# Ten entries of a step order, moved by 0.2 to 2 slots, in a two-block attention kernel

**Profiler page.** One profiled execution on the slowest core, in us unless ns is written; L12 is line 12 of the kernel. 1 busy time (PEld: TensorE's weight loads), 2 busy tenths in 40 slices (PEclk: granted clock), 3 DMA queues, 4 the chain that ended last, 5 costly groups with the idle time before them and its releaser, 6 DMA issues.

```text
span 876.0 us, 17757 instructions
## 1 busy us (share of the span) xinstructions
PE 777.3 (89%) x6664; PEld 430.1 (49%) x6664; DVE 584.7 (67%) x1225; ACT 525.9 (60%) x1068; POOL 262.3 (30%) x292
## 2 busy tenths in 40 slices
PE   4779898989879888999989898999988999999996
PEld 2334444544434333545545454545555776656653
DVE  7475667657776677576666667676726667787772
ACT  3225566556545556666767666766675665666563
POOL 5542555554343221021221313121222322111111
PEclk9668999999989989999999999999999999999999
DMA  5463333423333121111121211010133324444410
GB/s 127 116 156 88 106 106 83 129 94 88 102 100 97 45 61 25 30 46 47 36 57 36 58 36 57 22 39 1 53 102 89 112 76 125 125 126 128 131 32 16
DMA packets 65741, 67.97 MB, mean 78 GB/s; under 512 B 16084, under 2 KB 59736, under 8 KB 63928
## 3 DMA queue, kind: packets, MB, share of 16 engines
q1 hardware_dynamic: 65128, 66.53, 27.5%
q10 hardware_dynamic: 528, 0.31, 0.1%
HBM read 46.61 MB, written 19.78 MB: 76 GB/s over the span
## 4 chain that ended last, share of the span: by engine, by line
PE 66%; DVE 22%; issue 5%; ACT 4%; DMA 1%; SPq 1%; POOL 1%; ACTq 0%; POOLq 0%
DVE neg_max L1261 14%; PE o_bank L1025 14%; PE mx_bank L971 11%; PE misc L911 9%; PE st_bank L1000 9%; PE misc L806 4%; PE misc L813 3%; PE misc L866 3%; PE misc L919 3%; PE misc L832 2%; PE misc L799 2%; DVE rest L1237 2%; ACT probs L1182 2%; PE misc L888 2%; DVE ctx_sb L1323 1%
## 5 line engine op out<-in xcount | busy, mean ns | idle before, releaser
L1261 DVE TENSOR_REDUCE neg_max<-mx_bank 128x1 f32<-128x512 f32 (+3 forms) x640 | 411.2, 682 | 168.0 <-PE mx_bank L971 166.2
L1182 ACT ACTIVATE probs<-st_bank 128x512 f32<-128x512 f32 (+1 forms) x672 | 357.1, 569 | 191.5 <-PE st_bank L1000 190.1
L971 PE MATMUL mx_bank<-k_rows,q_rows 48*128 48x256 bf16 (+2 forms) x768 | 182.4, 349 | 36.6 <-DVE neg_max L1261 29.3
L1025 PE MATMUL o_bank<-probs,v_rows 128*32 128x256 f32 (+2 forms) x2688 | 176.9, 379 | 1.2 <-ACT probs L1182 1.0
L1000 PE MATMUL st_bank<-q_rows,k_rows 50*128 50x256 bf16 (+1 forms) x1216 | 148.6, 278 | 10.2 <-ACT probs L1182 9.5
L971 PEld LDWEIGHTS mx_bank<-k_rows,q_rows 48*128 48x128 bf16 (+1 forms) x768 | 49.5, 96 | 122.1 <-DVE neg_max L1261 94.2
L1000 PEld LDWEIGHTS st_bank<-q_rows,k_rows 50*128 50x128 bf16 (+1 forms) x1216 | 58.2, 98 | 98.4 <-issue 53.0
L1025 PEld LDWEIGHTS o_bank<-probs,v_rows 128*32 128x32 f32 (+1 forms) x2688 | 72.7, 110 | 66.3 <-issue 32.5
L911 PE MATMUL misc<-hT,w_ff 128*128 128x256 f32 x320 | 80.5, 395 | 4.6 <-ACT hT L1077 4.3
L911 PEld LDWEIGHTS misc<-hT,w_ff 128*128 128x128 f32 x320 | 58.9, 193 | 20.1 <-issue 6.4
L1393 POOL TENSOR_TENSOR ff_buf<-ff_buf 128x1280 f32<-128x1280 f32 x8 | 23.2, 2898 | 131.1 <-DVE ff_buf L1252 131.1
(11 more groups left out here) (129 smaller groups left out, 940.0 us busy)
## 6 DMA issues: line engine op xcount, KB each, us to landing
ctx_scr<-ff_buf SPq DMA_DIRECT2D x16, 384.0 KB, 3.5
k_rows<-ctx_scr SPq DMA_DIRECT2D x16, 240.0 KB
k_rows<-ctx_scr SPq DMA_DIRECT2D x24, 160.0 KB
kc_rows<-xT_scr SPq DMA_DIRECT2D x48, 80.0 KB
k_rows<-ctx_scr SPq DMA_DIRECT2D x8, 480.0 KB
qk_parts<-cakv_scr SPq DMA_DIRECT2D x8, 480.0 KB, 4.1
qk_scr<-qk_parts SPq DMA_DIRECT2D x16, 192.0 KB, 3.2
k_rows<-ctx_scr SPq DMA_DIRECT2D x8, 320.0 KB
```

The lines of the kernel that those rows point to most:

```text
L971: last = nc.tensor.matmul(mx_bank[no % MX_BANKS][0:n_q, r * f.nk:(r + 1) * f.nk], q_of(f, b)[row:row + f.rows, slot, q0:q0 + n_q], k_of(f, ...
L1025: last = nc.tensor.matmul(o_bank[HW * k:HW * (k + 1), half_of * f.nq:(half_of + 1) * f.nq], v_tile(f, b, kt, ks, GH * g + k), probs[0:ks, ...
L1182: nc.scalar.activation(probs[:, u % P_RING, k, 0:2 * f.nq], bank[:, 0:2 * f.nq], ACT.Exp, scale=f.scale).then_inc(exp_done, 1)
L1261: nc.vector.tensor_reduce(neg_max[c % 2][0:f.n_q, col:col + f.per_bank], mx_bank[no % MX_BANKS][0:f.n_q, 0:f.per_bank * f.nk].rearrange("p ...
```

**Timings so far.**

- median of 3 runs: 878.69 us (877.29 to 882.16)
- the profiled execution: 877.78 us, span of its records 876.0 us
- TensorE busy: 777.3 us (89%)
- VectorE busy: 584.7 us (67%)
- ScalarE busy: 525.9 us (60%)
- GpSimd busy: 262.3 us (30%)
- chain that ended last: TensorE 66%, VectorE 22%, issue 5%, ScalarE 4%

**Computes.**

```python
# first block, 20 heads of 8
h1 = _ln(x, n1_g, n1_b)
x = _attn(h1, h1, q1, k1, v1, o1_w, o1_b, 20) + x
h2 = _ln(x, n2_g, n2_b)
x = _attn(h2, context, q2, k2, v2, o2_w, o2_b, 20) + x
h3 = _ln(x, n3_g, n3_b)
a, g = jnp.split(h3 @ ff_w1 + ff_b1, 2, axis=-1)
x = a * jax.nn.gelu(g, approximate=False) @ ff_w2 + ff_b2 + x
# second block, 8 heads of 20; ca is the last 4 context tokens, enc the rest
residual = x
hs = _mha(x @ Wq, enc @ Wk, enc @ Wv)
ca_q1 = jnp.einsum('btc,th->bch', ca, Wq_ca)[:, indices, :]
ca_hs1 = _mha(ca_q1, residual, residual)
ca_hs2 = _mha(ca_hs1 @ Wq, ca @ Wk_ca, ca @ Wv_ca)
return (hs + ca_hs2) @ Wout + b_out + residual
```

**Modification.** Ten numbers of the table of places differ. `out` and `q` are the output projection and the query projection that follow a self attention; `lnT2`, `ffg` and `ffa` are the transpose of the third layernorm, the gate half and the value half of the feed-forward, after a cross attention; `xT` and `qt` are the transpose of the block's result and the text attention's query projection; `rows_cam` is a load; `cam2_5` is the last sum of the small attention on VectorE; `fin` is the last projection of a batch. The steps that are placed relative to one of these (the emptying of its bank, a layernorm's statistics, a store) move with it. The instructions and their sizes are the same.

```diff
     "outT": 6.5,
-    "out": 8.7,
+    "out": 9.2,
     "lnT1": 15.5,
-    "q": 19.6,
+    "q": 19.8,
     "outTc": 6.5,
     "outc": 8.7,
-    "lnT2": 15.5,
-    "ffg": 17.5,
+    "lnT2": 15,
+    "ffg": 17,
     "ffg_by": 2.4,
-    "ffa": 24.9,
+    "ffa": 25.4,
     "ffa_by": -0.99,
     "gelu": 24.3,
     "gate": 31,
     "ff2": 34.5,
     "ff2_by": 1,
-    "xT": 40,
-    "qt": 42.5,
-    "rows_cam": 36,
+    "xT": 40.3,
+    "qt": 44.5,
+    "rows_cam": 34.5,
...
-    "cam2_5": 25.3,
+    "cam2_5": 26.3,
     "hsumT": 8.3,
-    "fin": 13.7,
+    "fin": 11.7,
```

**Estimate beforehand.** The prediction took TensorE as the bound, with only its idle time able to change. It summed 4.8 us (cross attentions) and 2.1 us (last blocks) to about 7 us saved: 872 us, 80% between 862 and 881.

**Effect.** Faster: a run takes 1.2% less time than it did.

The changed kernel takes 868.64 us (median of 4 runs, 866.31 to 871.46) against 878.98 us for the kernel before (median of 4 runs): the ratio is 0.988, with a 95% interval of 0.9838 to 0.9921, which is some 10 us. The profiled execution took 869.31 us, its records span 866.6 us; TensorE is busy for 773.8 us (89%), VectorE for 587.7 us (68%).

The account below looks back on a forecast made before the run.

Parts of the forecast that it names:

- TensorE sets the pace: Whole kernel: TensorE busy 50.40, 55.97 and 55.36 of 60 us in the three stages; only its idle time can change.
- the layernorm's transpose fills the gap in front of a maximum: Cross batch: the transpose, half a slot earlier, fills the maximum pass's 0.56 us wait; part of 0.6 us saved per batch.
- the gate's gap shrinks: Cross batch: the gate's 0.56 us wait for ScalarE's hT shrinks as its producer starts sooner; part of the same 0.6 us.
- the query projection behind the turn of the attention's output helps: Cross batch: the 1.95 us query projection, moved behind the output's turning, covers VectorE's division; counted within the 0.6 us.
- The value projection: Cross batches: no gain counted; moved later, it could hold its bank longer and make the next output projection wait for VectorE.
- the moves among the self attentions are even: Self attentions: the output and query projection moves were taken as even, with no gain or loss.
- the small attention's later sum gives 0.3 us in each of seven last batches: Last blocks: with the 1.27 us sum one slot later, some maximum reductions free their banks first; 2.1 us in all.
- the last projection: Last projection of a batch: its move was taken as free.
- The strongest way to the other side: Cross batches: 0.7 us more wait in each of eight, no gap closed, gives 884 us; slower had chance 0.13.
- the 4.8 us counted for the cross attentions: Cross attentions: 0.6 of 1.12 us of waits saved per batch, over eight batches.

**Why the prediction was right in sign and size, and where its sum was wrong.**

The forecast was 872 us; the change measured 868.64 us, 10 us below the 879 us of before, where some 7 us were forecast. The main cause of the gain is the order of steps around waits that return in each batch. The period of a batch is the time from ScalarE's copy of one finished attention's output to the next such copy.

In a cross batch the transpose of the third layernorm now stands ahead of a pair of maximum matmuls that waited 0.56 us for their bank, and two blocks of the value projection stand together. With transpose, gate and value moved and nothing else the cross period was 46.96 instead of 47.94 us and the whole time's ratio 0.9899 (0.9859 to 0.9939). From the tenth to the sixteenth attention, where the granted clock was 1.00 before and after, the change took 280.63 instead of 285.10 us: 4.5 us.

In a self batch VectorE now empties a PSUM bank before it waits for the output projection, and TensorE's wait for that bank falls from 1.18 to 0.32 us in each of three batches. With the output and query projection moved and nothing else the ratio was 0.9921 (0.9893 to 0.9948), some 7 us. Only 2.6 us of it are these three waits, and one other batch gives 2.5 us back; how the rest comes about is shown only in part (below).

With these five entries moved and nothing else the kernel took 866.26 us, ratio 0.9844 (0.9811 to 0.9877): they are the whole gain.

- **That TensorE sets the pace, and that only its idle time can change.** Right in the main. No instruction went away. Of the 9.4 us by which the profiled span is shorter, TensorE's idle time makes 5.9; its busy time, which the forecast held fixed, fell by 3.5 us (777.3 to 773.8).
- **That the layernorm's transpose fills the gap in front of a maximum, and the gate's gap shrinks.** Right in mechanism. The forecast counted 0.6 us per cross batch for transpose, gate and query projection together; the transpose alone gave 0.61 us (period 47.33 us), and transpose and gate together 0.69 us (47.25 us). That the number was met so closely is luck in part, since one of its three sources gave nothing.
- **That the query projection behind the turn of the attention's output helps.** Wrong. Alone it left the cross period at 47.97 us and the time at ratio 1.0018 (0.9988 to 1.0048). The forecast looked at the wait that the projection would cover, not at the one that it covered already: without it, a maximum matmul waits 0.61 us for VectorE at its old place.
- **The value projection.** The forecast gave it no gain and named it as a risk. Half a slot later, with transpose and gate moved as well, it gave 0.3 us per cross batch: two blocks of f32 matmuls came to stand together, and the same matmuls took 4.35 instead of 4.65 us.
- **That the moves among the self attentions are even.** This is the step that failed by most. They were priced at zero without a row of the self stage's waits, although TensorE was idle the longest there (10 us in 60). In three batches the period fell by 0.86 us each. In a fourth the same entries cost: VectorE does maxima first, the output projection waits 2.26 us for its bank, and the period grows from 33.06 to 35.54 us; the granted clock in the 9 us around that wait was 0.84, where the kernel before had 1.00. What remains lies in the late self attentions and the start of the cross attentions, where the granted clock falls to 0.50, its lower level of 1.2 GHz, in short stretches. With the two entries alone, the time from the first attention to the tenth was 294.68 us, against 298.81 us in the kernel before, at the same mean granted clock of 0.96; four other kernels that left the self attentions as they were took 299.4 to 301.9 us at 0.95. So about 4 us go with the order and not with a higher mean clock. The rest may go with the length of the low stretches, which differs between profiles of the same order: one self period took 31.40 us in the profile of the kernel before and 34.24 to 34.42 us in the other four. In one of these the granted clock was 0.50 from 259 to 267 us, after TensorE had been busy for 1.69 of the 4 us ahead of that; in the kernel before it was 0.50 from 259 to 263 us, after 2.78 of the 4 us ahead. With the new order this period took 31.40 us once and 28.6 to 28.7 us twice. Whether the order makes the low stretches shorter, or chance did, is open.
- **That the small attention's later sum gives 0.3 us in each of seven last batches.** Too high: the stage from the sixteenth attention to the last took 193.16 us before and 193.19 us after. Five of the later periods gained 0.19 us each, but one lost 2.2 us (21.74 to 23.92 us) to a wait of TensorE for VectorE. With the query projection moved alone that period took 22.67 us, so 0.9 us of the loss come with it. The sum and the last projection were not run alone.
- **The strongest way to the other side, one more 0.7 us wait in each cross batch by later projections that hold their banks.** It did not come: the quiet cross batches of the changed kernel (those at a granted clock of 1.00) show a wait of 0.25 us ahead of the output projection, for ScalarE, where it was 0.31 us before, and each is 0.95 us shorter. The 0.7 us stood on no row.

The total was near partly by luck. The 2.1 us counted for the last blocks gave nothing, the 4.8 us counted for the cross attentions came out near (4.5 us over six of the eight) but in part from other steps than those named, and the self stage, left at zero, brought more than the 2.1 us that the last blocks lacked.

**What to carry to other kernels.**

In an engine that works its list in order, look at what stands behind a long wait: if that step frees what the pacing engine needs, exchange the two, even though neither is costly (0.86 us a batch here, in three batches, for the order of two VectorE instructions; in a fourth batch the same two moves cost 2.5 us, so look at every batch). Before a filler is moved into a gap, ask which gap it fills now. A schedule that repeats can be measured by its period between two marks in one profile, which shows 0.1 us a batch, where the whole times of the same kernel differ by several us.

**What the runs showed of the hardware.**

A small cast on VectorE, typically 0.17 us, took 1.44 us in one batch of the second block in the changed kernel. The timelines of VectorE, GpSimd and TensorE there:

```profile
721.66 1.44 DVE L1273 CAST m_parts<-neg_max 128x8 bf16<-128x8 f32 x1
...
720.69 1.15 POOL L1399 TENSOR_TENSOR q_parts<-rest,q_parts 80x512 bf16<-80x512 f32 x1
721.80 1.27 POOL L1413 TENSOR_TENSOR w_qk<-qk_parts,cam_e 96x640 f32<-96x640 f32 x1
...
723.63 0.27 PE L983 MATMUL misc<-ident_bf,m_parts 128*8 128x128 bf16 x2 [2.22 <-DVE m_parts L1274]
```

The cast ends at 723.10 us, with the second of two GpSimd instructions that follow each other (723.07 us), and TensorE waits 2.22 us in all for the step after it. The granted clock was 1.00 until this wait ended, and 0.78 on the mean from 721.80 to 726.80 us. The same 1.44 us cast stands in the kernel with the query projection moved alone, whose split on GpSimd moves with it; the same batch without that move has a cast of 0.26 us. It is not new: the kernel before has a cast of 1.42 us at 633.62 us and one of 0.82 us at 679.05 us, which end 0.04 and 0.02 us behind a GpSimd memset, and neither kernel with the moved projection has these two. So the move takes the clash from one place to another. The Trainium skill (SBUF — State Buffer, "Who interferes with whom") says that VectorE and GpSimd share a pair of SBUF ports, that a cast can take it, and that whoever issues first holds it for its whole instruction, with the other blocked. By that rule the cast waits for GpSimd, and the two ends, 0.03 us apart, agree; that a second GpSimd instruction, begun 0.14 us behind the cast, went ahead of it is more than the rule says. GpSimd's times in a profile are rough, so 0.14 us is not much to rest on.

Alternating types on TensorE has a price without a wait on record. In the cross attentions a block of four bf16 score matmuls is mostly followed by the next start after 0.22 to 0.23 us where a bf16 block follows (487.49 to 487.71 us with the query projection moved alone) and after 0.31 to 0.33 us, at places 0.4 to 0.5, where an f32 block follows (511.55 to 511.87 us with transpose and gate alone). A block of eight f32 matmuls of the feed-forward takes 1.92 us to the next bf16 start (511.87 to 513.79 us), sixteen on end 3.65 us (504.78 to 508.43 us with the value projection moved as well). Here f32 also means larger weights than the scores have; which of the two makes the price, no run separates.
